# Three results per token in rows of their own, plain scatters, and the sum in the last stage

### What does this kernel compute?

```python
logits = einsum('bsh,he->bse', x, Wr) + br
top_vals, top_idx = top_k(softmax(logits), 3)
out = zeros_like(x)
for e in range(12):
    mask = (top_idx == e).any(axis=-1)
    h = relu(x @ w1[e] + b1[e])              # 256 -> 640
    h = h @ w2[e] + b2[e]                    # 640 -> 256
    out = out + mask[..., None] * (w_e[e] * h)   # w_e: one mean weight per expert
pooled = out.mean(axis=1)                    # over the 100 tokens of a batch row
phi = sigmoid(relu(pooled @ Wp1 + bp1) @ Wp2 + bp2)
out = out * (1 - (phi > 0.7) * 0.8)
x = x1 + tanh(g_ffn) * out                   # x1: the result of the attention
```

### Which lines change?

Each of a token's three results now has a row of its own, 3200 rows apart. The scatters no longer add, nothing is cleared ahead of them, and they don't wait for each other. In the end three arrays are loaded instead of one, and VectorE adds them up, two additions of 128 x 1280 elements per piece, before the reduction of the piece.

```diff
-SLOTS = B * SQ
+SLOTS = TOPK * B * SQ
...
-                pool.iota(slots_i[:], pattern=[[0, TOPK], [0, NE]], base=1,
+                pool.iota(slots_i[:], pattern=[[B * SQ, TOPK], [0, NE]], base=1,
                           channel_multiplier=1).then_inc(const_ready, 1)
...
-        COPIES, PARTS, TPP = 1, 5, B * SQ // 128
+        COPIES, PARTS, TPP = 3, 5, B * SQ // 128
...
                     pool.wait_ge(always, 1)
-
-                    if t == 1:
-                        pool.wait_ge(res_cleared, 16)
-                    if t > 1:
-                        pool.wait_ge(y_stored[(t - 2) % OUT], 16 * RB * ((t - 2) // OUT + 1))
                     for r in range(RB):
                         pool.wait_ge(y_read, RB * (t - 1) + r + 1)
                         pool.indirect_dma_start(
                             out=ys, out_offset=bass.IndirectOffsetOnAxis(
                                 ap=slot[(t - 1) % AHEAD][:, r:r + 1], axis=0),
-                            in_=y_t[(t - 1) % OUT][:, r, :], in_offset=None,
-                            compute_op=ALU.add).then_inc(y_stored[(t - 1) % OUT], 16)
+                            in_=y_t[(t - 1) % OUT][:, r, :], in_offset=None).then_inc(y_stored[(t - 1) % OUT], 16)
...
-            act.wait_ge(always, 1)
-            act.dma_start(results[0], zero[:, 0:1, 0:D].broadcast_to([128, TPP, D])).then_inc(res_cleared, 16)
...
             for i in range(PARTS):
                 dve.wait_ge(res_in[i], 16 * COPIES)
+                dve.tensor_tensor(res[0][:, pieces[i], :], res[0][:, pieces[i], :], res[1][:, pieces[i], :],
+                                  ALU.add).then_inc(added, 1)
+                dve.wait_ge(added, 2 * i + 1)
+                dve.tensor_tensor(res[0][:, pieces[i], :], res[0][:, pieces[i], :], res[2][:, pieces[i], :],
+                                  ALU.add).then_inc(added, 1)
+                dve.wait_ge(added, 2 * i + 2)
                 dve.tensor_reduce(part_sum[:, i, :], res[0][:, pieces[i], :].rearrange("p i d -> p d i"), AX.X,
                                   ALU.add).then_inc(part_ready, 1)
```

### Where does the old version spend its time?

The page is one execution under the profiler, slowest core; times in us unless marked ns, Lnnn a source line. Parts: engine busy times, 40 slices in busy tenths (PEclk is TensorE's granted clock), DMA queues, the critical chain, the costliest instruction groups (busy, mean ns, idle before and its releaser), DMA issues. The chain is left out here.

```text
span 2280.3 us, 61866 instructions
## 1 busy us (share of the span) xinstructions
PE 2146.6 (94%) x23534; PEld 1870.1 (82%) x23534; DVE 1414.3 (62%) x3219; ACT 1162.3 (51%) x2765; POOL 803.2 (35%) x1200
## 2 busy tenths in 40 slices
PE   5899999999999999999999999999993799999994
PEld 4688888888888888888888888888872678888883
DVE  4777777777777777777777777777743111111114
ACT  1366666666666666666666666666651223333330
POOL 4323433433433433443343343344211133333331
PEclk9999999999999999999999999999986899999996
DMA  5555555555555555555555555555403686777775
GB/s 137 146 132 151 138 139 138 134 148 137 132 137 139 146 139 141 134 139 144 136 131 139 150 134 144 134 135 137 125 19 104 209 270 187 218 220 218 210 222 158
DMA packets 253683, 345.06 MB, mean 151 GB/s; under 512 B 90280, under 2 KB 170508, under 8 KB 253260
## 3 DMA queue, kind: packets, MB, share of 16 engines
q1 hardware_dynamic: 222716, 304.93, 50.2%
q0 software_dynamic: 20256, 23.21, 5.2%
q10 hardware_dynamic: 10416, 12.98, 1.7%
HBM read 155.83 MB, written 42.86 MB: 87 GB/s over the span
## 5 line engine op out<-in xcount | busy, mean ns | idle before, releaser
L569 DVE TENSOR_REDUCE max_part<-max_ps 100x1 f32<-100x512 f32 (+1 forms) x1536 | 994.7, 655 | 349.2 <-PE max_ps L809 325.2
L452 ACT ACTIVATE probs<-score_ps 128x400 f32<-128x400 f32 (+1 forms) x1536 | 753.6, 503 | 427.6 <-PE score_ps L792 419.5
L792 PE MATMUL score_ps<-q_stack,k_stack 97*128 97x200 f32 (+1 forms) x3072 | 618.4, 284 | 4.6 <-ACT probs L452 3.4
L809 PE MATMUL max_ps<-k_stack,q_stack 96*100 96x512 f32 (+1 forms) x1536 | 597.2, 389 | 10.1 <-DVE max_part L569 9.6
L792 PEld LDWEIGHTS score_ps<-q_stack,k_stack 97*128 97x128 f32 (+1 forms) x3072 | 476.0, 184 | 78.0 <-issue 32.8
L389 POOL TENSOR_TENSOR ctx_hi<-ctx_raw,zero_col 128x256 fp32r<-128x256 f32 (+1 forms) x384 | 213.3, 586 | 467.7 <-PE v_ps L823 427.4
L859 PE MATMUL pv_ps<-probs,v_ones 128*17 128x100 f32 x12288 | 307.5, 253 | 0.6 <-ACT probs L452 0.6
L859 PEld LDWEIGHTS pv_ps<-probs,v_ones 128*17 128x17 f32 x12288 | 261.9, 99 | 45.1 <-issue 37.5
L809 PEld LDWEIGHTS max_ps<-k_stack,q_stack 96*100 96x100 f32 x1536 | 257.2, 167 | 21.6 <-DVE max_part L569 16.3
L1222 ACT ACTIVATE hid<-h_ps,b_c 128x256 f32<-128x256 f32 x245 | 116.0, 474 | 311.3 <-PE h_ps L1378 311.3
L1122 POOL DMA_INDIRECT results_by_token<-y_t,slot x98 | 152.9, 1561 | 343.1 <-DVE y_t L1329 185.3
(11 more groups left out here) (186 smaller groups left out, 2289.5 us busy)
## 6 DMA issues: line engine op xcount, KB each, us to landing
k_stack<-k_hl SPq DMA_DIRECT2D x512, 128.0 KB, 2.6
w_raw<-in_w SPq DMA_DIRECT2D x98, 640.0 KB, 5.2
ctx_raw<-in_ctxT SPq DMA_DIRECT2D x64, 512.0 KB, 4.5
k_stack<-k_hl SPq DMA_DIRECT2D x512, 64.0 KB, 2.2
k_stack<-k_hl SPq DMA_DIRECT2D x256, 105.0 KB, 2.5
ctx_raw<-in_ctxT SPq DMA_DIRECT2D x32, 420.0 KB, 4.8
k_stack<-k_hl SPq DMA_DIRECT2D x256, 52.5 KB, 2.0
x_t<-rows_by_expert SPq DMA_DIRECT2D x49, 269.0 KB, 4.8
```

What stands on the lines that cost most here:

```text
L452: act.activation(probs[0:tw, n % PROBS, :], score_ps[n % 2][0:tw, 0:UH * SQ], ACT.Exp, scale=SCALE).then_inc(exp_done, 1)
L569: dve.tensor_reduce(max_part[b % 2][:, h, j:j + 1], max_ps[m % 2][0:SQ, 0:CW[j]], AX.X, ALU.max).then_inc(max_read, 1)
L792: ins = pe.matmul(score_ps[n % 2][0:TW[i], 2 * SQ * p:2 * SQ * (p + 1)], k_stack[b % 2][:, 2 * u + p, 128 * i:128 * i + TW[i]], q_stack[b ...
L809: pe.matmul(max_ps[m % 2][0:SQ, 0:CW[j]], q_stack[b % 3][0:96, h // 2, SQ * (h % 2):SQ * (h % 2) + SQ], k_stack[b % 2][0:96, h // 2, k0[j] ...
```

### How fast was the old version?

| what | us |
|---|---|
| median of 3 runs (2290.15 to 2294.42) | 2294.24 |
| time of the profiled execution | 2282.05 |
| its span in the profile | 2280.3 |
| TensorE busy in the span | 2146.6 (94%) |
| VectorE busy | 1414.3 (62%) |
| GpSimd busy | 803.2 (35%) |
| 1790 to 2240 us (tiles of the experts): TensorE busy of 450 | 442.70 |
| 2240 to 2281 us (end): TensorE busy of 41 | 9.20 |
| same, VectorE busy | 20.37 |

### What was expected?

TensorE was taken to bound the tiles, and after them an unoverlapped chain of scatter, loads and VectorE. +20 us last stage, -2 tiles, -2.5 at the end gave +15 us: 2309 us, range 2300 to 2318.

### Faster or slower?

Run time went up by 0.51%.

The changed kernel takes 2305.13 us (median of 5 runs, 2304.05 to 2305.98) against 2294.24 us before. The ratio is 1.0051, with a 95% interval of 1.0036 to 1.0066: slower by 8 to 15 us. The forecast was 2309 us, 2300 to 2318.

A forecast was written before the change was run, and what follows sets the result against it.

The forecast's parts named there:

- +20 us for the last stage: After the last tile: five pieces, each with three loads and two additions, summed near 35 us instead of 15.2, 20 us more.
- 2 us back in the tiles: Experts' tiles: TensorE and its weight loads waited 7.0 and 12.0 us for weights; less scatter traffic gives 2 us back.
- 2.5 us back at the end: Last tile's first scatter started at 2242.98, data there at 2240.47; no wait and a plain landing take off 2.5 us.
- What sets the last stage: Final loads and sums: transfer takes 5.6 us per piece, VectorE about 5.3 us, as much as the transfer.
- The first piece after about 7.5 us: Final loads: the first piece is whole about 7.5 us after the first issue, against 3.96 us before.
- An addition of some 1.45 us: VectorE in the last stage: each of two additions per piece, 1280 elements, takes some 1.45 us.
- The rate of 350 GB/s: Final loads: 9.83 MB come at the clearing's 350 GB/s, taking 28 us.
- No gain from dropping the clearing: Start of the experts' stage: clearing the results is off the path, as clears of the experts' padding run past its end.
- The other side: Tiles and end: all 12 us of weight waits go, last stage +14 us, about 2293 us; no chance of its own.

### Why was the prediction right, and which of its terms were off?

The kernel became slower, by 10.9 us of median (ratio 1.0051), because the last stage grew by 18.7 us, from 15.2 to 33.9 us between the first load issue and the last reduced piece, and nothing is left to overlap there. That new last stage alone, on the old scatters, cost 0.87% (1.0067 to 1.0107 of the kernel before; its stage took 33.7 us), and taking it off the changed kernel again left a kernel at 0.9961. The plain scatters gave 7.6 us back by the traces, 4.3 in the tiles and 3.3 at the end, and on the kernel before, alone, they ran at 0.9969. The forecast was +20 us for the last stage, 2 us back in the tiles and 2.5 us back at the end, +15 us in all. All three terms were off in the same direction, by 1.3, 2.3 and 0.8 us, so they did not make up for each other.

**What sets the last stage: nearly right.** The forecast said transfer and VectorE need about the same time per piece, 5.6 and 5.3 us, and let the slightly slower transfer set the pace. The measured pace is VectorE's 5.28 us, which it keeps with only one array loaded too; without the additions the pieces come 4.75 us apart. The two costs therefore largely hide each other, as forecast, but VectorE's is the one that shows. With one array and no additions the stage takes 15.1 us, with the additions alone 30.5, with the loads alone 28.6, and with both 33.9. Each alone costs 13.5 to 15.4 us, and both together 18.8.

**The first piece after about 7.5 us: right**, 7.44 us. **An addition of some 1.45 us:** 1.49 us. The Trainium skill ("VectorE: DVE Perf Modes", "The TRN2 errata") gives (N + 151) / 0.96 ns for an fp32 addition of two tensors and has it measured at 512 and 2048 elements; an estimate from it for 1280 elements is 1491 ns, and the trace agrees. **20 us for the whole stage:** 18.7. The rate of 350 GB/s was taken from the clearing, a write of zeros to DRAM, and is too low for these loads, which ran at 400 to 433 GB/s. So after the first piece the transfer stayed clear of VectorE's path. The better rate stood in the trace of the kernel before, whose five final loads read from DRAM in the same way (2248 to 2265 us in 40 slices):

```profile
GB/s 10 0 0 133 84 193 325 386 386 422 482 422 398 386 434 482 422 386 398 422 494 410 398 253 0 0 0 0 0 0 0 0 0 0 0 0 0 0 0 0
```

The sixteen slices from the first 386 to the last 398 are 420 GB/s in the mean, though single ones read up to 494. At that rate, an estimate, a piece of 1.97 MB takes 4.7 us, less than VectorE's 5.3.

**2 us back in the tiles: too small**, 4.3 us in the traces. The forecast saw little weight waiting and gave a part of it back. In fact every short wait for weights went: the weight loads waited 13 times before and once after. Twelve tiles had been late by 4.5 us together, and after the change TensorE ran them at an even 9.07 us each; only the wait beside the big load of the residual stayed, and it was longer by 0.8 us. The first tile took 0.6 us less, at a higher granted clock (0.87 instead of 0.84 over its first 19 us), which the forecast did not have. The kernel before with `compute_op` taken from its scatters and nothing else shows that the gain is the adding's doing: its tiles took 456.6 us, its weight loads waited 3 times, and it ran at 0.9969. The scatters' share of the DMA engines fell from 18.6% to about 8% in each kernel with plain scatters. That the freed DMA time lets the weights in earlier fits this, but is argued and not shown: GpSimd's own issue also fell, from 1.56 to 0.97 us. Against the second reading stands that in the tiles no engine is seen to wait for GpSimd; no run tells the two apart.

**2.5 us back at the end: near, 3.3 us, but part of its reason failed.** The forecast put it down mostly to dropping the wait for the tile before. The kernel that kept that wait and only stopped adding had the whole 3.3 us as well (3.30 against 3.21 us from the last result to the load). The wait was long because an adding scatter lands late: before, the second scatter of the last tile was issued 2.3 us after its data was there, and the loads could be issued 3.7 us after that. With plain scatters it is 0.3 and 2.45 us.

**No gain from dropping the clearing: right.** From the start of the experts' stage to the first matmul with weights it was 33.9 us before and 34.9 us after. The kernel before with plain scatters and the one with the new last stage, which both kept the clearing, took 36.2 and 34.4 us; three further kernels without it took 35.2 to 35.7 us.

**The other side** (the adding scatters delay the weights, all their waits go, and the last stage grows by 14 us only, as the loads come faster) came in part, and accounts for most of the distance between the measured +10.9 us and the forecast +15. The adding did delay the weights, and the loads did come faster. But one long wait has another cause and stayed, and the stage still grew by 18.7 us, as VectorE's 26.4 us of work on the five pieces is there at any rate of the loads.

The profiles alone would mislead. The one before shows an attention stage 10.2 us shorter than the one after, nearly the whole measured difference. But it was taken of an execution of 2282.05 us, 12.2 us below the median of its kernel. In five further profiles, each within 3 us of its kernel's median, the stage ended anywhere from 1753.0 to 1756.9 us: at 1754.0 and 1756.2 with the small array, and at 1753.0, 1754.6 and 1756.9 with the large one. And 32 executions of the kernel before on one chip ran from 2286.9 to 2299.3 us. So the size of the array doesn't order these ends. The 10.2 us do not arise in one place: the changed kernel's transfers of rows into the experts' list start 0.6 us earlier than those before at first, some 5 us later midway and 10.2 us later at the last. What makes the attention stage vary from one execution to the next was not tried.

### What carries over to other kernels?

An adding scatter costs the DMA engines more than twice the time of a plain one for the same bytes, so making it plain can pay even where TensorE is 94% busy; but weigh it against where the sum then goes. Here 7.6 us in and right after the tiles were bought with 18.7 us in a last stage that nothing overlaps. Where two new costs run side by side, don't add them: here either alone cost 13.5 to 15.4 us, and taking out only one won 3.5 to 5.3. Take a rate from the transfers most like the new ones, here the final loads and not the clearing.

### What was not expected of the hardware?

- Scatters of 128 rows of 1 KB with adding made three times the packets of the plain ones (13663 against 4512), and took a share of the DMA engines of 18.6% instead of 8.1%, for 12.4 MB in some 450 us. GpSimd spent 1561 ns on issuing one, instead of 970 ns.
- The weights' loads of 640 KB landed in 5.1 and 6.1 us (medians of the two kernels with adding scatters) and in 4.6 to 4.8 us in the five with plain ones. With the first the weight loads waited 13 and 16 times in the tiles, with the second 1 to 3 times.
- The final loads read DRAM at 400 to 433 GB/s, while the clearing wrote it at about 350 GB/s.
- The attention stage, the same code in every kernel here but for the numbers of the result rows, differed by up to 10 us between profiled executions.
